# Row marks of eleven tiles built by one two-tensor comparison in a graph network's count matrix

## The edit

The row marks are no longer made tile by tile. At the first and the twelfth of the 22 tiles of a block, one comparison of two broadcast tensors makes those of eleven tiles (128 x 11 x 128). They have two buffers of eleven tiles instead of four of one tile; the 1089 marks, their four buffers and the matmuls stay.

```diff
--- before.py
+++ after.py
@@ -851,7 +851,7 @@
         def sb(name, shape, dt=F32):
             return ctx.enter_context(nc.sbuf_tensor(f"count_{name}", shape, dt))
 
-        rows = sb("rows", [P, slots, P], BF16)
+        rows = sb("rows", [P, 2, SUB, P], BF16)
         marks = sb("marks", [P, slots, MB * SLOTS], BF16)
         held = sb("held", [P, 2, MB, SW], BF16)
         ps = ctx.enter_context(nc.psum_tensor("count_ps", [P, 2, 3, 512], F32))
@@ -868,9 +868,14 @@
             def step(b, i, h):
                 for t in range(tiles):
                     n, k = b * tiles + t, (h * tiles + t) % slots
+                    if t % SUB == 0:
+
+                        wait_for(dve, counted, n - SUB)
+                        nc.vector.tensor_tensor(rows[:, t // SUB, :, :],
+                                                m["ramp"][:, None, 0:P].broadcast_to([P, SUB, P]),
+                                                row_of[:, bass.ds(n, SUB)][:, :, None].broadcast_to([P, SUB, P]),
+                                                ALU.is_equal)
                     wait_for(dve, counted, n - (slots - 1))
-                    nc.vector.tensor_scalar(rows[:, k, :], m["ramp"][:, 0:P], row_of[:, bass.ds(n, 1)], None,
-                                            ALU.is_equal)
                     nc.vector.tensor_scalar(marks[:, k, :], m["ramp"][:, :], code[:, bass.ds(n, 1)], None,
                                             ALU.is_equal).then_inc(marked, 1)
             pair_steps(dve, n_sub, step)
@@ -885,7 +890,7 @@
                         wait_for(pe, evicted, pair - 1)
                     pe.wait_ge(marked, n + 1)
                     for c in range(3):
-                        last = nc.tensor.matmul(ps[:, bank, c, 0:MW], rows[:, k, :], marks[:, k, c * MW:(c + 1) * MW],
+                        last = nc.tensor.matmul(ps[:, bank, c, 0:MW], rows[:, t // SUB, t % SUB, :], marks[:, k, c * MW:(c + 1) * MW],
                                                 start=(t % 2 == 0), stop=(t % 2 == 1))
                     last.then_inc(counted, 1)
             pair_steps(pe, n_sub, step)
```

## What the kernel has to compute

```python
def _gcn_conv(x, src, dst, norm, W, b, num_nodes):
    h = x @ W
    msg = h[src] * norm[:, None]
    out = jax.ops.segment_sum(msg, dst, num_segments=num_nodes)
    return out + b
...
for W, b, g, be in ((W0, b0, g0, be0), (W1, b1, g1, be1)):
    h = _gcn_conv(h, src, dst, norm, W, b, N)
    h = _batchnorm(h, g, be)
    h = jax.nn.relu(h)
```

## Where the time went without the edit

| what | value |
|---|---|
| median of 3 runs | 9619.18 us (9608.14 to 9620.71) |
| the profiled execution: time, span | 9592.34 us, 9590.6 us |
| busy in the span: PE, DVE, ACT, POOL | 85%, 59%, 31%, 55% |
| `count_edges`: row marks L872, first and last start | 4318.1 and 5615.3 us, x2112 |
| L872 row marks, busy, mean | 526.9 us, 249 ns |
| L874 marks, busy, mean | 1059.9 us, 502 ns |
| L888 matmuls, busy, mean | 1143.7 us, 320 ns |
| L899 evictions, busy, mean | 1184.7 us, 1178 ns |

### Profiler output for the unedited kernel

The page is one execution under the profiler, slowest core; times in us unless marked ns, Lnnn a source line. Parts: engine busy times, 40 slices in busy tenths (PEclk is TensorE's granted clock), DMA queues, the critical chain, the costliest instruction groups (busy, mean ns, idle before and its releaser), DMA issues. The chain is left out here.

```text
span 9590.6 us, 175483 instructions
## 1 busy us (share of the span) xinstructions
PE 8143.0 (85%) x42333; PEld 4404.2 (46%) x42333; DVE 5702.8 (59%) x16860; ACT 3012.0 (31%) x4832; POOL 5279.7 (55%) x5564
## 2 busy tenths in 40 slices
PE   5888888888888888868888876999999489999982
PEld 3544445554554545534444453444444244444441
DVE  5888888888888888879999975111111221111114
ACT  2333333333333333329999953000000010000002
POOL 1777777777777777750000003766666256666650
PEclk8999999999999999989999998999999799999995
DMA  6666666666666666654555555877777477877783
GB/s 200 171 171 171 171 171 171 171 171 171 171 171 171 171 171 171 171 134 212 222 226 228 222 215 181 259 251 254 253 248 249 103 251 249 256 249 248 248 223 101
DMA packets 1010088, 1922.26 MB, mean 200 GB/s; under 512 B 242342, under 2 KB 843679, under 8 KB 996512
## 3 DMA queue, kind: packets, MB, share of 16 engines
q1 hardware_dynamic: 620614, 1075.64, 32.6%
q0 software_dynamic: 266496, 757.95, 29.2%
q10 hardware_dynamic: 122560, 83.43, 2.8%
HBM read 1535.57 MB, written 380.84 MB: 200 GB/s over the span
## 5 line engine op out<-in xcount | busy, mean ns | idle before, releaser
L987 POOL DMA_INDIRECT conv_rows<-conv_table,conv_idx x2304 | 2204.0, 957 | 2797.2 <-DMA conv_idx<-in_src 1753.8
L510 POOL DMA_INDIRECT msg_rows<-table,msg_idx x3232 | 3056.2, 946 | 987.9 <-issue 883.5
L1022 PE MATMUL conv_ps_dense<-conv_adj,split 128*128 128x484 bf16 x14112 | 3021.4, 373 | 143.1 <-DMA conv_adj<-counts 75.0
L526 PE MATMUL msg_ps_e<-wm,msg_ea_t 128*128 128x288 f32 x6464 | 1986.5, 448 | 574.2 <-DVE msg_rows L569 557.0
L1022 PEld LDWEIGHTS conv_ps_dense<-conv_adj,split 128*128 128x128 bf16 x14112 | 1350.3, 97 | 1687.5 <-issue 143.1
L526 PEld LDWEIGHTS msg_ps_e<-wm,msg_ea_t 128*128 128x128 f32 x6464 | 1198.3, 200 | 1298.9 <-DVE msg_rows L569 880.6
L538 PE MATMUL msg_ps_sum<-msg_hid,msg_onehot 128*64 128x257 f32 x6464 | 1609.6, 392 | 11.5 <-ACT msg_hid L745 11.5
L569 DVE TENSOR_TENSOR msg_rows<-msg_rows,msg_ps_e 128x576 f32<-128x576 f32 x1616 | 1213.7, 751 | 638.3 <-DMA msg_rows<-table,msg_idx 529.0
L1045 DVE TENSOR_TENSOR cols<-cols,conv_ps_dense 128x11 f32 x2112 | 353.4, 167 | 1931.9 <-DVE cols L1045 1300.2
L888 PE MATMUL count_ps<-count_marks,count_rows 128*128 128x363 bf16 x6336 | 1143.7, 320 | 204.5 <-ACT count_held L899 151.8
L899 ACT ACTIVATE count_held<-count_ps 128x1089 bf16<-128x1089 f32 x1056 | 1184.7, 1178 | 168.4 <-PE count_ps L888 164.7
(11 more groups left out here) (212 smaller groups left out, 3277.0 us busy)
## 6 DMA issues: line engine op xcount, KB each, us to landing
conv_adj<-counts SPq DMA_DIRECT2D x1344, 423.5 KB
counts<-count_held SPq DMA_DIRECT2D x96, 2964.5 KB, 8.6
msg_ea_t<-in_ea_t SPq DMA_DIRECT2D x404, 128.0 KB
msg_ea_n<-in_ea_n SPq DMA_DIRECT2D x404, 128.0 KB
msg_rows<-table,msg_idx POOLq DMA_INDIRECT x3232, 3.3
conv_rows<-conv_table,conv_idx POOLq DMA_INDIRECT x2304
msg_window<-acc ACTq DMA_DIRECT2D x404, 64.2 KB
acc<-msg_window ACTq DMA_DIRECT2D x404, 64.2 KB
```

Source lines behind the costliest of these rows:

```text
L510: nc.gpsimd.indirect_dma_start(rows[:, k, t, :], None, m["table"], bass.IndirectOffsetOnAxis(idx[:, k * TG + t:k * TG + t + 1], axis=0)).t ...
L526: last = nc.tensor.matmul(ps_e[:, c % 2, j, 0:TV], ea_t[:, k, t // QK, :], m["wm"][:, t % QK, :], start=True, stop=True)
L987: nc.gpsimd.indirect_dma_start(rows[:, r, t, :], None, m["conv_table"][layer], bass.IndirectOffsetOnAxis(idx[:, r * TG + t:r * TG + t + 1] ...
L1022: last = nc.tensor.matmul(ps_dense[k][:, 0:dense], m["split"][:, c * CH_B + b, q * D:(q + 1) * D], adj[:, n % A_RING, :, :, b * SW:(b + 1) ...
```

## A guess before measuring

The prediction took the ScalarE and TensorE loop over two PSUM banks as the bound, 2.46 us per four tiles. Adding 0.15 us in each of 192 pieces, about 29 us more, it forecast 9645 us, range 9610 to 9700 us.

## Timing with the edit

The kernel needs nearly the same time, 0.28% more.

| | before | with the change |
|---|---|---|
| median of 14 runs each, same chip | 9611.69 us (9606.27 to 9624.70) | 9641.62 us (9633.62 to 9652.36) |
| ratio, 95% interval | | 1.0028 (1.0020 to 1.0036) |
| profiled execution, span | 9590.6 us | 9632.0 us |
| VectorE instructions, busy | 16860, 5702.8 us | 14940, 5664.8 us |

The kernel became slower by 0.28%, 27 us by the ratio, although VectorE has 1920 instructions and 38.0 us of busy time less.

A forecast was written before the change was run, and what follows sets the result against it.

The forecast's parts named there:

- What sets the pace: Where the change acts, ScalarE and TensorE looping over two PSUM banks bound the kernel, 0.614 us per tile; VectorE does not.
- The 2.46 us: Time for four tiles in the ScalarE and TensorE loop: eviction 1.12, handover 0.19, six matmuls about 1.06, handover 0.09.
- a saving of 0.03 us per tile on VectorE: Rival: VectorE sets the pace through its marks, saving up to that over 2112 tiles, 9560 us; chance of faster 0.10.
- What the comparison costs: On VectorE, 1408 elements at 1.05 ns take about 1.63 us; its total per eleven tiles goes from 6.35 to 6.2 us.
- What the lump costs: One piece outlasts TensorE's at most four tiles: next mark after 2.78 us, wanted after 2.46; 0.15 us in 192 pieces, 29 us.
- The coarse term: Idle time in the ScalarE and TensorE loop takes up half or so of the 0.32 us, leaving 0.15 us per piece.
- The 0.32 us: Lateness of the next mark behind a piece: there after 0.23 + 0.42 + 1.55 + 0.50 + 0.08 = 2.78 us, wanted after 2.46 us.

## Afterwards

### Why the prediction was right

The forecast was 9645 us, the kernel before plus 29 us; the measured median is 9641.62 us, 29.9 us above the other median and 27 us by the ratio. Its account of the pace, of the comparison and of the cause held; the size of what idle time takes up was coarse.

- **What sets the pace.** The forecast said that ScalarE and TensorE, handing two PSUM banks to and fro, take 2.46 us for four tiles, and that VectorE, though almost always busy, does not set the pace. Right: with practically all row comparisons left out (2108 of 2112, 0.16 us each) the kernel took 9590.06 us against 9587.45 us beside it, ratio 1.0000 (0.9990 to 1.0009), although VectorE is busy for 1168.9 of 1200 us in the kernel before. The 2.46 us were put together as eviction 1.12, handover 0.19, six matmuls 1.06 and handover 0.09 us; the sum stands, but two evictions in a row overlap, so that one lasts 1.18 us (mean 1178 ns) and not half of the 2.24 us of two, and the handover behind it is 0.13 us. So no way of making row marks could have gained anything here, and a saving of 0.03 us per tile on VectorE was worth nothing.
- **What the comparison costs.** About 1.63 us for 1408 elements was worked out from comparisons and sums of 512 and 896 elements; it takes 1.618 us. VectorE's work for eleven tiles was said to fall from 6.35 to 6.2 us only, as eleven row steps of 0.16 us make way for one of about 1.55 us. In the trace VectorE's busy time per eleven tiles falls by 0.19 us, from 6.58 to 6.39 us (1168.86 us for 977 pairs of tiles, 1114.83 us for 959). Per element, the comparison with one number per partition takes (502 - 249) / (1089 - 128) = 0.26 ns, and the comparison of two tensors (3086 - 1618) / 1408 = 1.04 ns, four times as much. What is saved is the fixed part of ten instructions. The Trainium skill, page "VectorE: DVE Perf Modes", section "What auto-detection actually checks", says that a two-tensor operation gets past one element per cycle only if every tensor is of 16 bits and read with a step of one, while an operation with one tensor of 16 bits can take four. By that rule this comparison stays at one, as its row numbers are float32 and each is read 128 times over; the trace's ratio of four agrees. No run here separates these two reasons.
- **What the lump costs.** This is the main cause of the slowdown, and it was forecast: the kernel is slower by 0.28% because VectorE's eleven row comparisons now come in one stretch that TensorE's stock of marks does not cover; while the one comparison runs, VectorE makes no marks, and TensorE has four tiles at most in hand. The forecast had the next mark 0.32 us late and half of that taken up by idle time, 0.15 us for each of 192 pieces, 29 us. Measured in the trace: 0.13 us per piece, 25.0 us over the stage (1296.5 us before, 1321.5 us with the change). The runs single this out: with eleven buffers of marks instead of four and the same 192 comparisons of 1618 ns, the stage took 1295.5 us and the kernel 1.0002 (0.9992 to 1.0011) of the kernel before; with the same comparison in pieces of two tiles 1297.1 us and 1.0003 (0.9994 to 1.0013); with pieces of 22 tiles the stage took 174.5 us more.
- **The coarse term.** "Half or so is taken up" was a guess at the size, and that it came out near 0.13 us is partly luck, for the pieces are not alike. A piece at the twelfth tile of a block falls into the middle of a pair, finds TensorE with three tiles in hand and stops it for 0.20 us. Of the pieces at the first tile of a block, which find it with four, one cost 0.1 us (0.40 us of idle time instead of 0.3 us) and the next nothing (0.28 us). The 0.32 us also took for granted that VectorE is held back until the very last mark ahead of the piece; in the trace it was last held back three or four marks ahead of it. And the forecast left out the first piece, which puts off the first mark of the stage: 1.3 us.

### What to carry to other kernels

Merging many small instructions into one keeps or lowers an engine's total, but it makes the longest stretch in which that engine delivers nothing. Compare this stretch, with the instruction behind it and the handovers, with what is left of the consumer's stock when it begins (at most buffers times its time per item). Here VectorE made no mark for 1.53 us and needed 0.5 us for the next, against a stock of at most four tiles, 2.46 us, that was partly used up by then. That was enough to turn a saving of VectorE into 0.28% more, and either more buffers or pieces of two tiles brought the time back. And see first whether the engine sets the pace at all: VectorE was 97% busy, but it paused once per round of four tiles (0.56 us instead of 0.42 us between two starts), and leaving out nearly half of its instructions gained nothing.

### What the runs showed of the hardware

Two comparisons of VectorE overlap at their ends by about 0.08 us whatever their length: 249 ns of row marks and 0.16 us to the next start, 502 ns of marks and 0.42 us, 1618 ns of the large comparison and 1.53 us. A sum of mean durations therefore overstates what small instructions cost; the distance between starts is what counts.

TensorE's clock fell in the middle of a busy stage, and the length of the wait ahead of it does not tell when. With the row marks of 22 tiles made by one comparison, TensorE waited 1.6 to 1.9 us behind each piece. Behind a wait of 1.87 us, at the end of a stretch of 2.70 us in which it was busy for 0.83 us, the granted clock stood at 0.50 (1.2 GHz) for the next 3.1 us, and the time to the next piece was 2.75 us longer than without a piece instead of 1.73 us. Behind another wait of 1.87 us, 62 us later, it stood at 1.00 (twelve matmuls in 2.05 us), and once it was 0.50 behind a wait of 1.64 us. It fell at every sixth piece, every 92 us. The Trainium skill, page "TensorE: Matmul & The Clock Gate", section "Part 1: The HAM clock gate", says that the half clock is the default and that activity releases it; the trace agrees in so far as the clock was back at 0.97 in the 2.8 us behind these 3.1 us of matmuls without a break. With pieces of eleven tiles the clock was 1.00 between 4400 and 5600 us, as before the change, so it has no part in the slowdown there. In the first 22 us of the stage it was lower with the change, 0.75 against 0.91, and the first three evictions came 1.82 us apart. That may account for about 1 us of the 25.0 us, as four pieces later on cost about 0.5 us, which is 24 us for all 192.
